# Polynomial-feature layer with joined products: the first transfers in another order, and all sums of weight blocks on VectorE

### What does this kernel compute?

```python
pairs = combinations(range(64), 2)       # 2016
trips = combinations(range(64), 3)       # 41664
pw = x[:, pairs[:, 0]] * x[:, pairs[:, 1]]
tp = x[:, trips[:, 0]] * x[:, trips[:, 1]] * x[:, trips[:, 2]]
feats = concatenate([x, pw, tp], axis=1)             # x is (512, 64)
h = feats @ W + b                                    # W is (43744, 512)
hn = (h - mean(h)) * rsqrt(var(h) + 1e-5) * gamma + beta
y = relu(hn)
```

### What was edited?

Four things. The sums T3 and T4 go from GpSimd to VectorE, in VectorE's own queue, and GpSimd keeps the products and sums of features. The bias is transferred once, into the slot of w_raw that the first E load uses later, on the SyncE queue behind the gathers of tiles 2 and 3; the first drain of each part of acc adds it from there, and the first E load waits for those four drains. x for the scales is the second transfer of the SyncE queue. The features of tile 1 are built before the first split of W, those of tile 2 before the second, and ScalarE copies their factors before its first two copies of W; the later head loads on ScalarE's queue are issued where VectorE's split that frees their slots lies behind.

```diff
@@ -111,7 +111,7 @@
 OPENS = ("P1", "P5", "P2")
 ONE = D
 
-BY = {"T1": "DVE", "T2": "DVE", "T3": "POOL", "T4": "POOL"}
+BY = {"T1": "DVE", "T2": "DVE", "T3": "DVE", "T4": "DVE"}
 
 
 @dataclass
@@ -563,6 +563,8 @@
             two = two_buffer(0) if n == 8 else prod_two(n)
             return [(hi, lo, two if n in (6, 7) else halves(two))]
 
+        bias = w_raw[:, RINGS, :]
+
         def result(m):
             return (right, prod)[m // 2][:, m % 2, :]
 
@@ -619,7 +621,9 @@
                 if at.after_lo:
                     sp.wait_ge(lo_ready, at.after_lo)
                 if at.kind == "E" and at.count == 1:
+
                     sp.wait_ge(selected, SELECTED)
+                    sp.wait_ge(drained, BT)
                 if at.after_t:
                     sp.wait_ge(t_ready[BY["T4"]], at.after_t)
                 s0, s1 = at.slots[0], at.slots[-1] + 1
@@ -672,14 +676,18 @@
                     sp.dma_start(to[0:LAST_ROWS, 1, :], q_list[at + P:at + P + LAST_ROWS, :]).then_inc(two_in[s], 16)
 
             sp.dma_start(w_raw[0:D, RAW - 1, :], x_t).then_inc(start_in[0], 16)
+            sp.dma_start(scale[:, :, 0:D], x.rearrange("(m p) d -> p m d", p=P)).then_inc(x_in, 16)
             pair_loads, rest_loads = {}, []
             for n, at in enumerate(LOADS):
                 if at.first >= PAIR_END:
                     rest_loads.append(n)
                 elif n >= len(HEAD):
                     pair_loads.setdefault(at.first, []).append(n)
-            for f in range(SELECTED, 6):
-                gather(f)
+            gather(2)
+            gather(3)
+            sp.dma_start(bias, b.to_broadcast([P, OUT])).then_inc(acc_in, 16)
+            gather(4)
+            gather(5)
             for q, first in enumerate(PAIR_FIRST):
                 for n in pair_loads[first]:
                     load(n)
@@ -837,17 +845,16 @@
                 act.dma_start(w_raw[:, at.slots[0]:at.slots[-1] + 1, :], src).then_inc(w_landed[at.kind], 16)
 
             act.dma_start(w_raw[0:D, RAW - 2, 0:SELECTED * 2 * P], sel).then_inc(start_in[1], 16)
-            head = 0
-            while not LOADS[head].after_lo:
-                load_head(head)
-                head += 1
-            act.dma_start(scale[:, :, 0:D], x.rearrange("(m p) d -> p m d", p=P)).then_inc(x_in, 16)
-            for m in range(BT):
-                act.dma_start(acc[:, m, :], b.to_broadcast([P, OUT])).then_inc(acc_in, 16)
+            load_head(0)
+            load_head(1)
+            head = 2
             for u, unit in enumerate(UNITS):
                 for kind, n in BUILDS_BEFORE.get(u + ACT_LEAD, []) if u + ACT_LEAD < N_UNITS else []:
                     build_hi(kind, n)
-                if head < len(HEAD) and LOADS[head].after_lo + 1 <= u:
+                if u < SELECTED:
+                    act.wait_ge(selected, u + 1)
+                    nc.scalar.copy(right[:, u, :], psum[:, BT + 2 * u + 1, :]).then_inc(factor_copied, 1)
+                while u and head < len(HEAD) and LOADS[head].after_lo < u:
                     load_head(head)
                     head += 1
                 rows = rows_of_pack(unit.pack) if unit.what == "pack" else P
@@ -859,10 +866,6 @@
                     act.wait_ge(w_landed[LOADS[unit.load].kind], landed(unit.load))
                 nc.scalar.copy(w_hi[0:rows, unit.ring:unit.ring + unit.width, :],
                                w_raw[0:rows, unit.raw:unit.raw + unit.width, :]).then_inc(hi_ready, 1)
-                if u == 1:
-                    for f in range(SELECTED):
-                        act.wait_ge(selected, f + 1)
-                        nc.scalar.copy(right[:, f, :], psum[:, BT + 2 * f + 1, :]).then_inc(factor_copied, 1)
             for m in range(BT):
                 act.wait_ge(veps_ready, m + 1)
                 nc.scalar.activation(small[:, m, 1:2], small[:, m, 0:1], ACT.Sqrt).then_inc(root_ready, 1)
@@ -930,20 +933,20 @@
                     dve.wait_ge(drained, ACC_LAST[at.m])
                 nc.vector.scalar_tensor_tensor(
                     out=acc[:, at.m, :], in0=psum[:, at.bank, :], scalar=scale[:, at.m, at.column:at.column + 1],
-                    in1=acc[:, at.m, :], op0=ALU.mult, op1=ALU.add).then_inc(drained, 1)
+                    in1=acc[:, at.m, :] if ACC_LAST[at.m] else bias, op0=ALU.mult, op1=ALU.add).then_inc(drained, 1)
                 ACC_LAST[at.m] = n + 1
 
             done = 0
             for u, unit in enumerate(UNITS):
                 for kind, n in BUILDS_BEFORE.get(u, []):
                     build_lo(kind, n)
+                if u < SELECTED:
+                    build_first(u)
                 split_lo(u)
                 while own and max(ADDS[own[0]].unit - ADD_LEAD, ADDS[own[0]].lo - 1) <= u:
                     add(own.pop(0))
-                if u == 1:
-                    for f in range(SELECTED):
-                        build_first(f)
-                    dve.wait_ge(acc_in, 16 * BT)
+                if u == 2:
+                    dve.wait_ge(acc_in, 16)
                     dve.wait_ge(scales_ready, 1 + len(JOINED))
                 while done < len(DRAINS) and DRAINS[done].unit + DRAIN_LEAD <= u:
                     drain(done)
```

### What did one profiled run look like?

One profiled execution on the slowest core, in us unless ns is written; L12 is line 12 of the kernel. 1 busy time (PEld: TensorE's weight loads), 2 busy tenths in 40 slices (PEclk: granted clock), 3 DMA queues, 4 the chain that ended last, 5 costly groups with the idle time before them and its releaser, 6 DMA issues.

```text
span 939.4 us, 10587 instructions
## 1 busy us (share of the span) xinstructions
PE 878.5 (94%) x3758; PEld 708.7 (75%) x3758; DVE 754.3 (80%) x789; ACT 315.3 (34%) x387; POOL 315.6 (34%) x213
## 2 busy tenths in 40 slices
PE   6979988899999899999999999999999999999996
PEld 3757866677787677878787787878787888877885
DVE  2957999989998799798999999898979444455576
ACT  1331333333332333333333333343333331232441
POOL 2420564324636374271635536271506000000000
PEclk9979999999999999999999999999999999999998
DMA  7553145246354543839081745543260323544631
GB/s 215 189 188 107 62 156 184 71 165 207 132 212 161 199 156 126 286 105 325 7 294 64 257 101 192 162 137 130 81 233 19 117 101 114 162 152 134 206 123 45
DMA packets 72894, 142.72 MB, mean 152 GB/s; under 512 B 6873, under 2 KB 6873, under 8 KB 72841
## 3 DMA queue, kind: packets, MB, share of 16 engines
q1 hardware_dynamic: 64553, 121.39, 38.9%
q0 software_dynamic: 4144, 13.57, 3.8%
q10 hardware_dynamic: 4144, 7.08, 2.5%
HBM read 127.40 MB, written 14.61 MB: 151 GB/s over the span
## 4 chain that ended last, share of the span: by engine, by line
PE 47%; DVE 24%; SPq 10%; issue 9%; DMA 8%; ACT 0%; DVEq 0%; POOL 0%; ACTq 0%; POOLq 0%
PE psum L995 16%; PE psum L996 16%; PE psum L997 16%; DVE w_lo L904 14%; SPq L652 10%; DVE acc L931 7%; DMA w_raw<-w 6%; DVE w_raw L921 2%; DMA right<-x_t 2%; DVE a_lo L897 1%; DVE f_lo L897 0%; SPq L632 0%; SPq L641 0%; ACT w_hi L860 0%; POOL prod L747 0%
## 5 line engine op out<-in xcount | busy, mean ns | idle before, releaser
L904 DVE TENSOR_TENSOR w_lo<-w_raw,w_hi 128x1024 fp32r<-128x1024 f32 (+1 forms) x344 | 425.6, 1267 | 93.2 <-ACT w_hi L860 85.3
L995 PE MATMUL psum<-w_hi,a_hi 128*128 128x512 f32 x1130 | 448.2, 397 | 49.5 <-DVE w_lo L904 43.1
L860 ACT CAST w_hi<-w_raw 128x1024 fp32r<-128x1024 f32 (+1 forms) x344 | 280.9, 840 | 562.4 <-PE psum L997 274.7
L996 PE MATMUL psum<-w_lo,a_hi 128*128 128x512 f32 x1130 | 443.4, 392 | 0.0
L997 PE MATMUL psum<-w_hi,a_lo 128*128 128x512 f32 x1130 | 443.1, 392 | 0.0
L995 PEld LDWEIGHTS psum<-w_hi,a_hi 128*128 128x128 f32 x1130 | 214.1, 189 | 113.2 <-DVE w_lo L904 60.3
L785 POOL TENSOR_TENSOR w_raw<-w_raw 128x1024 f32<-128x1024 f32 (+1 forms) x68 | 182.1, 2696 | 328.8 <-DVE w_raw L921 308.4
L931 DVE SCALAR_TENSOR_TENSOR acc<-psum,scale,acc 128x512 f32<-128x512 f32 x300 | 208.9, 743 | 75.6 <-PE psum L997 75.6
L997 PEld LDWEIGHTS psum<-w_hi,a_lo 128*128 128x128 f32 x1130 | 214.1, 189 | 45.4
L996 PEld LDWEIGHTS psum<-w_lo,a_hi 128*128 128x128 f32 x1130 | 214.3, 190 | 43.3
L747 POOL TENSOR_TENSOR prod<-left,right 128x512 f32<-128x512 f32 (+1 forms) x50 | 81.5, 1632 | 43.0 <-DMA right<-x_t 26.6
(11 more groups left out here) (42 smaller groups left out, 107.7 us busy)
## 6 DMA issues: line engine op xcount, KB each, us to landing
w_raw<-w SPq DMA_DIRECT2D x25, 1280.0 KB, 8.7
w_raw<-w SPq DMA_DIRECT2D x14, 1024.0 KB, 13.5
w_raw<-w SPq DMA_DIRECT2D x16, 768.0 KB, 6.5
w_raw<-w SPq DMA_DIRECT2D x23, 512.0 KB, 11.2
q_list<-prod POOLq DMA_DIRECT2D x35, 256.0 KB, 5.9
left<-q_list SPq DMA_DIRECT2D x9, 512.0 KB, 4.0
p_list<-prod POOLq DMA_DIRECT2D x16, 256.0 KB, 5.7
right<-q_list SPq DMA_DIRECT2D x8, 512.0 KB, 5.1
```

Source lines behind the costliest of these rows:

```text
L860: nc.scalar.copy(w_hi[0:rows, unit.ring:unit.ring + unit.width, :], w_raw[0:rows, unit.raw:unit.raw + unit.width, :]).then_inc(hi_ready, 1)
L904: nc.vector.tensor_tensor(w_lo[0:rows, unit.ring:unit.ring + unit.width, :], w_raw[0:rows, unit.raw:unit.raw + unit.width, :], w_hi[0:rows ...
L995: nc.tensor.matmul(psum[:, bank, :], hi, wh, start=start, stop=False, skip_group_check=True)
L996: nc.tensor.matmul(psum[:, bank, :], hi, wl, start=False, stop=False, skip_group_check=True)
```

### What were the times without the change?

| | value |
|---|---|
| median of 3 runs | 940.25 us |
| profiled execution, its own time | 941.25 us |
| span of the profile | 939.4 us |
| TensorE matmul busy | 878.5 us (94%) |
| VectorE busy | 754.3 us (80%) |
| ScalarE busy | 315.3 us (34%) |
| GpSimd busy | 315.6 us (34%), of it 182.1 us sums of W's blocks |
| mean granted TensorE clock | 0.988 |
| 0 to 60 us: TensorE busy / VectorE busy | 44.5 / 31.8 us |
| 125 to 200 us: TensorE / VectorE / GpSimd busy | 66.9 / 69.9 / 32.8 us |
| 200 to 300 us | 95.7 / 98.4 / 54.1 us |
| 300 to 400 us | 94.0 / 86.0 / 42.1 us |
| 400 to 500 us | 97.1 / 91.9 / 46.9 us |
| 500 to 600 us | 95.4 / 92.1 / 47.4 us |
| 700 to 800 us | 97.7 / 61.8 / 15.2 us |

### Faster or slower?

Run time went down by 2.5%.

The changed kernel takes 916.68 us (median of 4 runs, 915.72 to 918.87) against 940.61 us before (4 runs, 939.69 to 941.88). The ratio is 0.9748, 95% interval 0.9725 to 0.9771: a gain of 23.9 us. The profiled execution took 915.72 us with a span of 913.9 us.

A forecast was written before the change was run, and what follows sets the result against it. From 125 us on TensorE was taken as the limit. Gains of 6 to 10 us in steady groups, 2 to 5 in earlier joined groups and 2 to 4 in the head sum to 10 to 19: 926 us, range 917 to 936.

The forecast's parts named there:

- The sign: Whole kernel: faster by over 0.2% given chance 0.88, within 0.2% 0.06, slower 0.06.
- the mechanism in the joined groups: Joined groups: GpSimd's sums stretch VectorE's splits and sums, so TensorE waits for w_lo; moving the sums shrinks those waits.
- the head: Kernel start: bias landing a few us sooner and tile 1's features ready before the second split give 2 to 4 us.
- the three terms of the sum: Gains in steady groups (6 to 10 us), earlier joined groups (2 to 5) and the head (2 to 4): 10 to 19 us.
- the steady groups: Six late joined groups: TensorE's idle 2.3 us a group shrinks by 1 to 2 us, giving 6 to 10 us.
- VectorE gets no heavier: Steady group: six added sums cost VectorE 6.2 us, less stretching saves 8.7, so 46.2 us busy becomes about 44.
- The fear: Joined groups: sums queue before splits, VectorE needs about 50 us or more a group, time near 945 us; slower had 0.06.
- Earlier joined groups: Joined groups from 125 to 450 us: a gain of 2 to 5 us, part of TensorE's idleness there being late transfers.

The follow-up runs named there:

- the head alone: The changed kernel with the sums T3 and T4 put back on GpSimd, all else of the change kept: 936.04 us, ratio 0.9926 to the kernel before.

### Why the gain was larger than predicted

The kernel took 916.68 us, 23.9 less than before; 926 us, in a range of 917 to 936, was predicted. The sign was right, and so was the mechanism in the joined groups; in the head the gain did not come the way that was forecast. Two of the three terms of the sum, the steady groups and the head, were too small.

**The main cause is that GpSimd no longer reads SBUF for sums of W's blocks while VectorE makes its own sums and splits.** With the sums T3 and T4 moved to VectorE and the head left as it was, the kernel took 919.95 us against 942.63 (22.7 us less), and the six steady groups, the last of the 16 joined groups, 287.6 us instead of 302.9. What holds VectorE up is seen by sorting its instructions after 125 us by what GpSimd did meanwhile (mean us, count; those that met both a sum and a product are left out; widths are of 128 partitions):

| VectorE's instruction | GpSimd without such work | with a sum of W's blocks (before) | with a product (before) | with fills only (run with fills) |
|---|---|---|---|---|
| two inputs in SBUF, 1024 wide | 1.22 (155) | 2.18 (43) | 2.14 (21) | 1.22 (75) |
| two inputs in SBUF, 512 wide | 0.68 (127) | 1.96 (27) | 1.51 (6) | 0.68 (41) |
| drain, one input in PSUM | 0.74 (156) | 0.74 (45) | 0.74 (41) | 0.75 (74) |

Only instructions with two inputs in SBUF are stretched, and only beside a GpSimd instruction that reads. Not each of them is: of the 43 wide ones (1024) beside a sum 20 kept 1.21 to 1.28 us, the others took 2.1 to 3.4. The Trainium skill, page SBUF — State Buffer, section Who interferes with whom, states this as a rule: a VectorE instruction with two SBUF inputs contends with a GpSimd instruction that reads SBUF, not with one that only writes it. The trace agrees: 1.22 us beside fills, 2.18 us beside sums.

Two runs put the reading back, or only the work without it. With the sums on VectorE and 62 useless subtractions on GpSimd, for whose results no other engine waited, the kernel took 944.77 us in the one execution that was measured, all of the gain lost; part of that came with stretches at the lower clock level in three steady groups. With fills at the same places it took 923.96, and the groups in which GpSimd only filled kept their 47.6 us.

The rival was that a sum takes 1.22 us on VectorE and 2.4 to 3.25 on GpSimd, and is handed over between engines; it would have left the useless subtractions without effect. As a smaller share it isn't seen either. In the trace of the kernel before TensorE stood 12 times in the six steady groups, 13.7 us in all, and each time the split that it waited for had begun right behind VectorE's previous instruction: VectorE was not waiting for a sum, its own instructions were long. One such place, in a group without products of features (VectorE, then GpSimd's first sum beside it, then TensorE):

```profile
661.74 1.21 DVE L904 TENSOR_TENSOR w_lo<-w_raw,w_hi 128x1024 fp32r<-128x1024 f32 x1
662.88 1.40 DVE L931 SCALAR_TENSOR_TENSOR acc<-psum,scale,acc 128x512 f32<-128x512 f32 x2
664.20 8.39 DVE L904 TENSOR_TENSOR w_lo<-w_raw,w_hi 128x512 fp32r<-128x512 f32 x3
```

```profile
661.96 9.54 POOL L785 TENSOR_TENSOR w_raw<-w_raw 128x512 f32<-128x512 f32 x4 [0.69 <-DVE w_raw L921]
```

```profile
667.08 0.50 PE L995 MATMUL psum<-w_hi,a_hi 128*128 128x512 f32 x1 [0.61 <-DVE w_lo L904]
...
670.41 0.50 PE L995 MATMUL psum<-w_hi,a_hi 128*128 128x512 f32 x1 [1.67 <-DVE w_lo L904]
```

The three splits of the third row, one of 512 and two of 1024 elements, took 2.83, 3.40 and 2.31 us; without GpSimd they take 0.68, 1.22 and 1.22. In these groups the useless subtractions brought back only 0.7 of 2.9 us, since 4.1 us of VectorE's time was stretching there against 8.0 in the kernel before, and it fell on three sums and on none of those three splits.

**VectorE gets no heavier: right.** About 44 us a group were forecast, down from 46.2; it was busy for 45.0. Two rows were misread on the way. The stretching in a group was put at 12.7 us, but a 512-wide sum of 2.88 us lies across each end of the window that was read, and both were counted where a group has one such sum; with one of them the stretching is 10.5 us, and the same working gives 45.9. And GpSimd's four sums in 9.54 us, called 512 wide, are merged in that row: two are 512 and two 1024 wide. The fear that the sums standing in VectorE's queue ahead of the splits would set the pace near 945 us did not come true, since the products of features stretched a group's splits and sums by 2.7 to 3.9 us and not by 10.

**The steady groups: the term that was mis-sized.** A group was to win 1 to 2 us, six of them 6 to 10; they won 15.5 us, from 302.9 to 287.4. Two things were wrong. First, what was to be won was read as TensorE's recorded idle time, 50.5 - 48.2 = 2.3 us. But the group ran down to its 210 matmuls at 0.227 us each, 47.6 us, so there were 2.9 us to win. The rest is hidden in the records: a matmul's record lasts 0.39 us while the next one starts after 0.227, so the last record before a wait covers 0.16 us of it, and the matmul after the first one behind a wait starts 0.34 us later instead of 0.227. With two waits a group this makes most of the missing 0.6 us. Second, I took the stretching by the products (4 us assumed, up to 3.9 found) as keeping part of the waits alive. It does so only where it strikes a sum and the split behind it, which TensorE needs next: this happened in one group of six, which took 49.4 us (a sum of 2.81 and a split of 2.30 us in a row, and TensorE stood 1.5 us). In the others it fell on splits made ahead, and cost nothing. With GpSimd held back by waits alone it never struck there, all six groups took 47.6 us, and the kernel 914.05 us.

**Earlier joined groups: about right.** 2 to 5 us were forecast for the first ten joined groups, 4.7 measured. With the sums moved alone they won 6.3 us. From the kernel before to the changed one, TensorE's waits there for splits that VectorE made right behind its previous instruction fell from 14.7 to 6.4 us, and those for late transfers of W rose from 4.1 to 7.7.

**The head: too small, and for a wrong reason.** 2 to 4 us were forecast from an earlier bias; the changed kernel reaches the first joined group 6.5 us earlier. The bias came later than before: issued at 15.7 us behind the gathers, it landed at 28.6, and VectorE waited 12.0 us for it instead of 7.8. TensorE began 3.3 us sooner (11.4 against 14.7 us), had lost that by the sixth unit of work (37.1 against 35.0 us), and won near 55 us: before, it stood 6.6 us for a late tile of features and then ran at the lower of its two clock levels for part of the stretch (mean granted clock 0.64 from 60 to 70 us, with the head alone 1.00). With the head's part alone the kernel took 936.04 us against 942.63. Moving only the transfer of x gave 1.3 us (941.58 against 942.9) and left that wait in place, so it is not the cause; which of the other moves brings the tile 6 us earlier was not tried. The two parts don't add up: 22.7 and 6.6 us alone, 23.9 together. By the traces the head's part alone reaches the first joined group 8.3 us earlier and loses 2.1 of that in the next ten groups, and together with the moved sums it reaches it only 6.5 us earlier; why was not tried.

### What carries over to other kernels?

Before work is put on GpSimd because its share is low, look at what it does to VectorE: sort VectorE's instructions of one shape by whether GpSimd was reading SBUF beside them. Here 68 sums cost VectorE more when GpSimd made them than when it made them itself (754.3 us busy before, 724.5 with 68 instructions more). What reading on GpSimd is left should fall beside VectorE's drains from PSUM or beside splits made ahead, and what a group can win is measured against the pace of its matmuls (0.227 us each), not against recorded idle time.

### What did the runs show of the hardware?

- Fills of SBUF by GpSimd did not stretch VectorE's two-input instructions at all: 1.218 us in 75 cases against 1.218 alone.
- The holding up goes both ways: a 512-wide product of GpSimd that took 1.30 us alone took up to 5.85 us beside VectorE's sums and splits (at 320.7 us of the changed kernel, where five wide instructions of VectorE in a row kept 1.22 us each), and a sum of 1.22 us on VectorE up to 2.82 us beside products.
- Holding GpSimd back with waits on events, no work moved or removed, brought the one steady group that took 49.4 us to 47.6. The whole kernel took 914.05 against 916.68 us, but in different sittings, and the intervals of the ratios (0.9664 to 0.9728 and 0.9725 to 0.9771 to the kernel before beside each) just touch, so it isn't shown that the whole kernel is faster by it.
- One row of 2 KB sent to 128 partitions (256 KB) took 12.9 us from issue to landing behind the gathers of two tiles.
